# Attention scores as pairs of matmuls on the two 64-row halves of the array

## The edit

The 128 rows of the array are used as two halves of 64 rows (r = 0, 1), four heads each. BD holds 4 copies of the queries and not 8, half the elements; its mask, mask4, is the sum of two halves of the old mask, which is now made once in BD's own memory at the start. A.b is still 4 matmuls of 256 columns, each on 64 rows. ST.b was 12 matmuls of 256 columns on 128 rows and is 24 of 128 columns on 64 rows. Neighbouring matmuls take different halves of the rows and write different PSUM banks (lo = r * 512 + ...). The scores thus lie in another order in the two banks; the maximum, the matmuls that add it and PV follow this order. ORDERS and BANKS are as before.

```diff
--- before.py
+++ after.py
@@ -253,7 +253,7 @@
         ident = sb("ident", [P, P])
         identb = sb("identb", [P, P], BF16)
         collapse = sb("collapse", [P, BT, P], F16)
-        mask8 = sb("mask8", [P, 8, SQ], F16)
+        mask4 = sb("mask4", [P, 4, SQ], F16)
         mask_o = sb("mask_o", [P, 4, DK])
         same_b = sb("same_b", [P, P])
         mask_c = sb("mask_c", [P, P])
@@ -285,7 +285,7 @@
         prod = sb("prod", [P, D])
         s_last = sb("s_last", [P, H])
         xres = sb("xres", [P, D])
-        BD = split("BD", [P, 2, BT, 8, SQ])
+        BD = split("BD", [P, 2, BT, 4, SQ])
         cs = split("cs", [P, 2, KD, SK])
         ks = split("ks", [P, 2, 2, SK])
         vs = split("vs", [P, BT, 2, NQ, DK * 4 + 1])
@@ -381,8 +381,8 @@
 
             q4 = qs[n][:].rearrange("p g (b q) -> p (g b) q", b=BT)
             return engine.tensor_tensor(BD[n][:].rearrange("p g b h q -> p (g b) h q"),
-                                        q4.unsqueeze(2).to_broadcast([P, 2 * BT, 8, SQ]),
-                                        mask8[:].unsqueeze(1).to_broadcast([P, 2 * BT, 8, SQ]), ALU.mult)
+                                        q4.unsqueeze(2).to_broadcast([P, 2 * BT, 4, SQ]),
+                                        mask4[:].unsqueeze(1).to_broadcast([P, 2 * BT, 4, SQ]), ALU.mult)
 
         def bank_read(item, turn):
 
@@ -449,8 +449,8 @@
         ]
         late_in = sem("late_weights_in")
         POOL_ZEROED = 2
-        POOL_CONSTANTS = 16
-        POOL_PREP = 22
+        POOL_CONSTANTS = 17
+        POOL_PREP = 23
         ACT_FEATURES = 4
         ACT_ATTENTION = 8
         ACT_PREP = 13
@@ -564,11 +564,13 @@
                 link(g.affine_select(out=ident[:], in_=ident[:], compare_op=ALU.not_equal, fill=1.0, base=0,
                                      pattern=[[-1, P]], channel_multiplier=1))
                 link(g.tensor_copy(identb[:], ident[:]))
-                link(g.memset(mask8[:], 1.0))
-                link(g.affine_select(out=mask8[:], in_=mask8[:], compare_op=ALU.is_ge, fill=0.0, base=0,
+                mask8 = BD[0][:, 0, 0:2].rearrange("p b h q -> p (b h) q")
+                link(g.memset(mask8, 1.0))
+                link(g.affine_select(out=mask8, in_=mask8, compare_op=ALU.is_ge, fill=0.0, base=0,
                                      pattern=[[-DK, 8], [0, SQ]], channel_multiplier=1))
-                link(g.affine_select(out=mask8[:], in_=mask8[:], compare_op=ALU.is_ge, fill=0.0, base=DK - 1,
+                link(g.affine_select(out=mask8, in_=mask8, compare_op=ALU.is_ge, fill=0.0, base=DK - 1,
                                      pattern=[[DK, 8], [0, SQ]], channel_multiplier=-1))
+                link(g.tensor_tensor(mask4[:], mask8[:, 0:4], mask8[:, 4:8], ALU.add))
                 link(g.memset(mask_o[:], 1.0))
                 link(g.affine_select(out=mask_o[:], in_=mask_o[:], compare_op=ALU.is_ge, fill=0.0, base=0,
                                      pattern=[[-SQ, 4], [0, DK]], channel_multiplier=1))
@@ -1011,7 +1013,8 @@
                     if not t.first:
                         dve.wait_ge(*pe_at["S1"].after(prev, "ST", b))
                         dve.wait_ge(*dve_at["S1"].after(prev, "mx", b))
-                    v.tensor_reduce(nmax[:, b, :], bank("A", b).rearrange("p (j n) -> p j n", j=NQ), AX.X, ALU.max,
+                    v.tensor_reduce(nmax[:, b, :].rearrange("p (g r) -> p r g", g=2),
+                                    bank("A", b).rearrange("p (r g n) -> p r g n", r=2, g=2), AX.X, ALU.max,
                                     negate=True).then_inc(*dve_at["S1"].step("max", b))
                 elif kind == "PV":
                     b, = arg_
@@ -1334,9 +1337,11 @@
                     b, = arg_
                     queries = [dve_at["P"].after(t, "bdhi")] if b == 0 else []
                     wait_all(*bank_free, *queries, act_at["S1"].after(t, "kh1", b))
-                    for j in range(NQ):
-                        q = BD[0][:, j // 2, b].rearrange("p h q -> p (h q)")[:, j % 2 * P:(j % 2 + 1) * P]
-                        last = mm(out[:, j * SK:(j + 1) * SK], q, ks[0][:, b % 2, j // 2], True, True)
+                    for g in range(2):
+                        for r in range(2):
+                            rows_, lo = slice(64 * r, 64 * (r + 1)), r * 512 + g * SK
+                            last = mm(out[:, lo:lo + SK], BD[0][rows_, g, b].rearrange("p h q -> p (h q)"),
+                                      ks[0][rows_, b % 2, g], True, True)
                     last.then_inc(*pe_at["S1"].step("A", b))
                 elif kind == "ST":
 
@@ -1345,21 +1350,24 @@
                     wait_all(*bank_free, *queries, dve_at["S1"].after(t, "kl1", b))
                     for m in range(2):
                         for g in range(2):
-                            k = [ks[n][:, b % 2, g, m * P:(m + 1) * P] for n in range(2)]
-                            q = [BD[n][:, g, b].rearrange("p h q -> p (h q)") for n in range(2)]
-                            split_product(out[:, m * 512 + g * 256:m * 512 + (g + 1) * 256],
-                                          [(k[0], k[1], q[0], q[1])], start=(g == 0), stop=False)
+                            for lo_k, lo_q in ((0, 0), (0, 1), (1, 0)):
+                                for r in range(2):
+                                    rows_, lo = slice(64 * r, 64 * (r + 1)), r * 512 + m * 256 + g * P
+                                    mm(out[:, lo:lo + P], ks[lo_k][rows_, b % 2, g, m * P:(m + 1) * P],
+                                       BD[lo_q][rows_, g, b].rearrange("p h q -> p (h q)"),
+                                       m == g == lo_k == lo_q == 0, False)
                     pe.wait_ge(*dve_at["S1"].after(t, "max", b))
                     for m in range(2):
                         for j in range(NQ):
-                            last = mm(out[:, m * 512 + j * P:m * 512 + (j + 1) * P],
-                                      nmax[:, b, j:j + 1].to_broadcast([P, P]), identb[:], False, True)
+                            lo = j % 2 * 512 + m * 256 + j // 2 * P
+                            last = mm(out[:, lo:lo + P], nmax[:, b, j:j + 1].to_broadcast([P, P]), identb[:], False, True)
                     last.then_inc(*pe_at["S1"].step("ST", b))
                 elif kind == "PV":
                     b, = arg_
                     wait_all(*bank_free, pool_at["S1"].after(t, "plo", b), dve_at["S1"].after(t, "vl", b))
                     for j in range(NQ):
-                        p = [[ps[n][:, b % 2, m, j * P:(j + 1) * P] for n in range(2)] for m in range(2)]
+                        p = [[ps[n][:, b % 2, j % 2, m * 256 + j // 2 * P:m * 256 + (j // 2 + 1) * P] for n in range(2)]
+                             for m in range(2)]
                         w = [[vs[n][:, b, m, j, :] for n in range(2)] for m in range(2)]
                         last = split_product(out[:, j * 65:(j + 1) * 65],
                                              [(p[m][0], p[m][1], w[m][0], w[m][1]) for m in range(2)])
```

## What the kernel has to compute

```python
def _L0_xattn_ref(Q, K, V, Wq, bq, Wk, bk, Wv, bv, Wo, bo):     # Q: (128, 32, 256), K = V: (128, 257, 256)
    def proj(x, W, b):
        y = jnp.einsum('bsd,de->bse', x, W.T) + b
        return y.reshape(B, -1, H, Dk).transpose(0, 2, 1, 3)     # H = 16, Dk = 16
    q, k, v = proj(Q, Wq, bq), proj(K, Wk, bk), proj(V, Wv, bv)
    scores = jnp.einsum('bhqd,bhkd->bhqk', q, k) / np.sqrt(Dk)
    attn = jax.nn.softmax(scores, axis=-1)
    out = jnp.einsum('bhqk,bhkd->bhqd', attn, v)
    out = out.transpose(0, 2, 1, 3).reshape(B, -1, D)
    return jnp.einsum('bsd,de->bse', out, Wo.T) + bo

x = x + _L0_xattn_ref(_layernorm(x), ctx_1024, ctx_1024, ...)
x = x + _L0_attn_ref(_layernorm(x), ...)     # linear attention with softmax features
x = x + _L0_ffn_ref(_layernorm(x), ...)      # slot routing and a GRU step
```

## Where the time went without the edit

| | before |
|---|---|
| time, median of 3 | 2184.43 us |
| span of the profiled execution | 2182.1 us |
| PE (TensorE matmul) busy | 1915.1 us, 88% |
| PEld (weight loads, beside PE) busy | 1565.7 us, 72% |
| DVE (VectorE) busy | 1867.1 us, 86% |
| ACT (ScalarE) busy | 1383.4 us, 63% |
| POOL (GpSimd) busy | 1265.7 us, 58% |
| share of PE in the chain that ended last | 34% |
| share of DVE in that chain | 30% |
| share of "issue" in that chain | 22% |

### Profiler output for the unedited kernel

The page is one execution under the profiler, slowest core; times in us unless marked ns, Lnnn a source line. Parts: engine busy times, 40 slices in busy tenths (PEclk is TensorE's granted clock), DMA queues, the critical chain, the costliest instruction groups (busy, mean ns, idle before and its releaser), DMA issues.

```text
span 2182.1 us, 56471 instructions
## 1 busy us (share of the span) xinstructions
PE 1915.1 (88%) x17382; PEld 1565.7 (72%) x17382; DVE 1867.1 (86%) x4066; ACT 1383.4 (63%) x4078; POOL 1265.7 (58%) x1018
## 2 busy tenths in 40 slices
PE   4799988989888988988989988898988898998985
PEld 3677776777777777777777777677777677777753
DVE  4589998898899898898898889889889889889973
ACT  2476766666667766667666666666666766666742
POOL 3666566565556565556665656656555656555631
PEclk8799999999999999999999999999999999999986
DMA  6010000000000000001000000000000000000000
GB/s 208 28 36 20 30 26 30 29 17 18 30 25 30 30 29 8 27 25 29 30 29 8 27 30 25 30 29 15 20 30 25 30 30 29 8 27 25 8 3 5
DMA packets 40719, 61.88 MB, mean 28 GB/s; under 512 B 8928, under 2 KB 18016, under 8 KB 40032
## 3 DMA queue, kind: packets, MB, share of 16 engines
q1 hardware_dynamic: 40544, 60.26, 8.7%
HBM read 55.78 MB, written 4.46 MB: 28 GB/s over the span
## 4 chain that ended last, share of the span: by engine, by line
PE 34%; DVE 30%; issue 22%; POOL 9%; ACT 2%; DVEq 1%; SPq 1%; DMA 1%; POOLq 0%
PE psum L1217 29%; PE psum L1402 4%; DVE ks_lo L998 4%; DVE s_new L1201 3%; DVE arg L1096 2%; DVE lg L1139 2%; DVE nmax L1014 2%; DVE vs_lo L1004 2%; POOL gu L680 2%; DVE arg L1082 2%; POOL gu L684 2%; POOL cs_lo L634 2%; DVE fsum L1088 2%; DVE gu L1198 1%; DVE fmx L1079 1%
## 5 line engine op out<-in xcount | busy, mean ns | idle before, releaser
L664 POOL TENSOR_TENSOR arg<-arg,fsum 128x1024 f32<-128x1024 f32 x128 | 249.3, 1957 | 214.9 <-DVE fsum L1090 214.9
L643 POOL TENSOR_TENSOR ps_lo<-pf,ps_hi 128x1024 f16<-128x1024 f32 x128 | 287.3, 2245 | 86.6 <-ACT pf L778 86.6
L800 ACT ACTIVATE arg<-psum,fmx 128x64 f32<-128x64 f32 x1024 | 310.2, 365 | 4.9 <-DVE arg L1082 4.8
L1402 PE MATMUL psum<-ident,arg 128*128 128x128 f32 x1024 | 171.9, 309 | 107.4 <-DVE vs_lo L1004 106.2
L800 ACT ACTIVATION_READ_ACCUMULATOR arg<-psum,fmx 128x1 f32 x1024 | 260.5, 258 | 0.0
L1402 PEld LDWEIGHTS psum<-ident,arg 128*128 128x128 f32 x1024 | 136.3, 164 | 114.9 <-issue 107.7
L819 ACT COPY featT<-psum 128x512 f32<-128x512 f32 x256 | 153.9, 604 | 86.5 <-PE psum L1402 85.8
L1014 DVE TENSOR_REDUCE nmax<-psum 128x4 bf16<-128x1024 f32 x128 | 155.2, 1213 | 54.3 <-PE psum L1217 54.3
L634 POOL TENSOR_TENSOR cs_lo<-ctx_in,cs_hi 128x512 f16<-128x512 f32 x128 | 179.9, 1407 | 21.2 <-ACT cs_hi L748 21.1
L757 ACT ACTIVATE ks_hi<-psum,bkc 128x256 f16<-128x256 f32 x256 | 111.5, 506 | 124.6 <-PE psum L1217 124.6
L648 POOL TENSOR_TENSOR oms_lo<-om,oms_hi 128x288 f16<-128x288 f32 x128 | 93.7, 733 | 155.6 <-ACT oms_hi L785 155.6
(11 more groups left out here) (274 smaller groups left out, 6971.2 us busy)
## 6 DMA issues: line engine op xcount, KB each, us to landing
ctx_in<-in_ctx SPq DMA_DIRECT2D x128, 256.0 KB, 3.1
kv_last<-kv_last_scratch SPq DMA_DIRECT2D x128, 64.0 KB, 1.9
x_in<-in_x SPq DMA_DIRECT2D x32, 128.0 KB, 2.0
out<-y_out SPq DMA_DIRECT2D x32, 128.0 KB, 1.7
arg<-in_aWq SPq DMA_DIRECT2D x1, 1024.0 KB, 4.8
featT<-in_aWk SPq DMA_DIRECT2D x1, 1024.0 KB, 7.3
ctx_in<-in_aWv SPq DMA_DIRECT2D x1, 1024.0 KB, 6.0
arg<-in_aWo SPq DMA_DIRECT2D x1, 1024.0 KB, 9.5
```

Of the source, the lines that this page charges most:

```text
L643: g.tensor_tensor(ps[1][:, b % 2], pf[:, b % 2], ps[0][:, b % 2], ALU.subtract)\
L664: g.tensor_tensor(f, f, fsum[:, c, 1].rearrange("p h s -> p (h s)").unsqueeze(2) .to_broadcast([P, 16, HD]), ALU.mult).then_inc(*pool_at[" ...
L800: last = s.activation(arg[:, c, h, 1], bank("F", c)[:, h * HD:(h + 1) * HD], ACT.Exp, bias=fmx[:, c, 1, h:h + 1], scale=-1.0, accum_out=fs ...
L1402: last = pe.transpose(out[:, h * P:(h + 1) * P], arg[:, c, 4 * i + h].rearrange("p s f -> p (s f)"), ident[:])
```

## On the chip

The edit cost 1.6% of the run time.

The changed kernel took 2218.78 us (median of 4 runs, 2218.18 to 2220.78) against 2184.39 us before: a ratio of 1.0156, 95% interval 1.0142 to 1.0171, so 34 us slower. The prediction was 2163 us with a range of 2132 to 2188.

A forecast was written before the change was run, and what follows sets the result against it. The prediction took VectorE to set the pace around the score stages except ST.1, where TensorE held the chain. Gains of 14 us there and 7 us elsewhere made 21 us off, giving 2163 us, range 2132 to 2188.

The forecast's parts named there:

- The overlap: In ST, 24 matmuls of 128 columns run two at a time, 0.03 us each: 0.72 us in place of 1.31.
- The cost of changing the mode: 16 changes per tile between whole-array and half-array matmuls, at half of 0.16 us each: 41 us against the saving.
- The TensorE time saved net: A and ST save 0.81 us per batch, 104 us over 128 batches; less 41 us for switches, about 63 us.
- the part on the path: At ST.1, in TensorE's 3.93 us stretch of the chain: 0.59 us less two switches, about 0.45 us per tile, 14 us.
- 7 us for other places: VectorE's halved masking multiply, GpSimd's halved twin and A.0 ahead of the next keys: 7 us together.
- the 21 us of the sum: Whole forecast gain: 14 us at ST.1 plus 7 us elsewhere, 21 us off the kernel's time.
- an earlier A or ST only waits longer: Around the score stages other than ST.1, VectorE sets the pace, so finishing scores sooner only lengthens TensorE's wait; no size given.
- The way to the other side that I named: Pairs do not overlap, switches cost their full 0.16 us, 82 us, a quarter on the path: 2205 us; chance of slower 0.18.

## Review

### Why the prediction was wrong

**The main cause: the granted clock.** The change made the kernel 34 us slower because the TensorE time that it saved became waiting, and TensorE was then granted its half clock (1.2 in place of 2.4 GHz) more often. The mean granted clock fell from 0.948 to 0.926. The number that shows it: with none of the change, only one of the three products of the full scores left out (0.44 us of TensorE time per batch), the kernel took 2221.83 us at a clock of 0.925, the same as the changed kernel's 2218.78 us. And the changed kernel took 2182.42 us when ten matmuls whose results are overwritten were put into TensorE's wait for s_new (the new state of the GRU step, which VectorE makes), and 2180.61 us with 24 more in its other long wait. The Trainium skill, "TensorE: Matmul & The Clock Gate", Part 1, says that the throttled state is the default one and that activity releases it. The trace agrees in that the half clock stands behind waits: of 26 steady turns (the middle of the run) none had it right behind the wait for s_new while that wait was 1.48 us (before), 11 had it at 1.91 us (after), and none at 0.81 us (filled). It doesn't follow every such wait: two neighbouring turns both waited 1.91 us, and the same work then took 3.49 us in one and 5.15 us, at a mean clock of 0.67, in the other.

**The overlap was right, partly by luck.** I put the 24 half-array matmuls of the full scores at 0.72 us; they took 0.67 us, in pairs 0.056 us apart. Loads of weights for each of them did not hold them up. But the row that I took 0.03 us per matmul from shows whole-array matmuls of 65 columns, one after another. It says nothing of two halves at once, so the price of 0.028 us per matmul came close without the row showing why.

**The cost of changing the mode was right in size.** I took 0.08 us per change between whole-array and half-array matmuls, half of a bound of 0.16 us, and the half was a guess; the gaps measured 0.09 us each. The Trainium skill, "TensorEngine Tiling (Array Packing)", Key Properties, says that a change of tiling mode drains TensorE; the trace has a gap of 0.09 us at such a change and none between the pairs. The TensorE time saved net, about 63 us by forecast, was about 60 us.

**The first step that failed: the part on the path.** I counted 14 us for the shorter full scores of one of the four batches, because the chain of waits showed TensorE for 3.93 us in that stretch, and 7 us for other places. With the clock held by filler in both kernels, the whole change is worth 2185.41 - 2180.61 = 4.8 us and not the 21 us of the sum, and a steady turn 0.1 us (64.8 against 64.7 us). The trace of the kernel before has the reason. TensorE's 3.93 us ended at 1008.49 us, and the chain goes through them because VectorE's sequencer stood at a wait until then (line 1077, at 1008.51 in the chain). VectorE itself was busy with an earlier instruction until 1010.13, and took the next one without a pause:

```profile
1008.18 1.95 DVE L946 TENSOR_SCALAR xn<-x,mv,rstd 128x256 f32<-128x256 f32 x1
1010.05 0.86 DVE L998 SCALAR_TENSOR_TENSOR ks_lo<-psum,bkc,ks_hi 128x256 f16<-128x256 f32 x2
```

This second instruction starts 8.18 us after the s_new product (1001.87) in the kernel before, and as late in both kernels with filler, with the long scores (1003.08 and 1011.26) and with the short ones (1000.64 and 1008.82). So the 0.45 us saved ahead of it were worth nothing there.

**The second and costly one: "an earlier A or ST only waits longer".** A and ST are the two score stages, and I took it that TensorE finishing them earlier costs nothing. TensorE's wait for s_new grew from 55.2 to 70.3 us in total (1.48 to 1.91 us in a turn) and the one ahead of the first feature transpose from 106.2 to 120.9 us, and the clock fell with it. None of the 26 steady turns before had a mean clock of 0.92; nine after did, and they took 67.5 us in place of 64.7 us. The profile before had the warning in it: a mean granted clock of 0.95, and matmuls of 65 columns that start 0.055 us apart behind the 3.9 us wait, where elsewhere they start 0.03 us apart:

```profile
1029.67 0.65 PE L1402 MATMUL psum<-ident,arg 128*128 128x128 f32 x4 [3.89 <-DVE vs_lo L1004]
...
1031.67 0.24 PE L1217 MATMUL psum<-vs_hi,ps_hi 128*128 128x65 f16 x1
1031.72 0.24 PE L1217 MATMUL psum<-vs_lo,ps_hi 128*128 128x65 f16 x1
```

**How the half clock makes a turn longer.** In the two neighbouring turns of the changed kernel (65.07 and 67.63 us) VectorE waits at two points for the slowed TensorE. Its start of line 1210, which reads the product of the stretch behind s_new, comes 1.66 us later in the slow turn:

```profile
1084.96 0.42 DVE L1210 TENSOR_TENSOR y_out<-psum,x2b 128x256 f32<-128x256 f32 x1
1151.69 0.42 DVE L1210 TENSOR_TENSOR y_out<-psum,x2b 128x256 f32<-128x256 f32 x1 [1.59 <-PE psum L1220]
```

VectorE stays that late from then on. Behind the feature transposes, where both turns have a half clock for a part (mean clock 0.72 and 0.65 over the 8.8 us from the first transpose on), its wait for TensorE is 0.76 us in place of 0.20:

```profile
1114.28 0.23 DVE L1169 TENSOR_SCALAR rw<-psum 128x64 f32<-128x64 f32 x1 [0.20 <-PE psum L1220]
1181.86 0.23 DVE L1169 TENSOR_SCALAR rw<-psum 128x64 f32<-128x64 f32 x1 [0.76 <-PE psum L1220]
```

These two make 2.2 of the 2.6 us; the rest came up between them and was not followed.

**The way to the other side that I named was not the one.** I had 2205 us if pairs failed to overlap and switches cost their full bound. Neither came about. The slower kernel came from the saving, and not from a cost of the new matmuls.

What stays open: why one wait of 1.91 us is followed by the half clock and the next one isn't, and why work added at the transpose also removes most of the slow stretches behind s_new, 37 us later. No run here tests either.

### What to carry to other kernels

This is drawn from one kernel. Before shortening TensorE work, look at whether TensorE already waits for another engine in every round, and whether its granted clock falls there. If both hold, time saved on TensorE may buy nothing and can cost the clock of the work behind the wait; take the time out of the engine that is waited for, or put overwritten matmuls into the wait, as 10 of them (1.1 us a turn) did here: the changed kernel went from 2218.78 to 2182.42 us. To know what a TensorE saving is worth, compare both versions with the clock held by such filler: here 4.8 us, where the plain comparison says 34 us the other way.

### What the runs showed of the hardware

- Two matmuls on the two 64-row halves of the array, writing different PSUM banks, ran together at the pace of one: 0.056 us per pair of 128 columns, each with its own weight load. Twelve on one half in a row also started 0.056 us apart each: done half after half, the 24 of a stage took 1.15 us in place of 0.67.
- Each change between whole-array and half-array matmuls left a gap of 0.09 us. For A (the scores in high parts alone), 4 matmuls of 256 columns, the two gaps ate the 0.22 us saved almost entirely.
- Removing 0.44 us of TensorE work per batch (56 us in all) made the kernel 36 us slower (2221.83 against 2185.59 us), and adding 3.7 us of overwritten matmuls per turn did not slow the kernel before at all (2185.41 us).
- The clock fell to half behind TensorE's wait for s_new in 11 of 26 turns where that wait was 1.91 us, and in none of 26 where it was 1.48 us. It did so in only 5 of 26 at 1.91 us when the other long wait was filled.
- Where a half-clock stretch falls matters more than how much there is: with the filler at the transpose the mean clock was 0.971 and the time 2188.73 us, with the filler at s_new 0.945 and 2182.42 us.
